# Narrow products of 128 columns in place of 256 half filled with zeros, in a fused attention and feed-forward block

## The diff under test

The scores no longer widen a last piece to 256 columns. In the context products the last key tile of each side is done on the right 128 columns alone, ahead of the last product of the tile before it. For units of the first half of the queries the two parts of a side become one.

```diff
-NSMALL = 256
...
             width = (first_tile(n) + 1) * P
             if width <= QB:
-                return [(0, max(width, NSMALL))]
-            return [(0, QB), (QB, max(width, QB + NSMALL))]
+                return [(0, width)]
+            return [(0, QB), (QB, width)]
...
             left, right = [(0, 0, half - 1), (0, half - 1, 2 * half - 2)], [(1, 0, half), (1, half, 2 * half)]
+            if half < TPB:
+                left, right = [(0, 0, 2)], [(1, 0, 4)]
...
                 c = slice(side * 2 * P, (side + 1) * 2 * P)
+                right = slice((2 * side + 1) * P, (side + 1) * 2 * P)
                 tiles = b * TPB + 2 * side + 2
-                for j in range(j0, j1):
+                for j in range(j0, min(j1, tiles - 1)):
                     at = j + TPB * (1 - b)
                     pe.matmul(CTX[:, c], v_hi[:, j, :], pT_hi[:, at, c], start=(j == 0), stop=False)
                     pe.matmul(CTX[:, c], v_hi[:, j, :], pT_lo[:, at, c], start=False, stop=False)
-                    mm = pe.matmul(CTX[:, c], v_lo[:, j, :], pT_hi[:, at, c], start=False, stop=(j == tiles - 1))
+                    if j == tiles - 2:
+                        pe.matmul(CTX[:, right], v_hi[:, j + 1, :], pT_hi[:, at + 1, right], start=False, stop=False)
+                        pe.matmul(CTX[:, right], v_hi[:, j + 1, :], pT_lo[:, at + 1, right], start=False, stop=False)
+                        pe.matmul(CTX[:, right], v_lo[:, j + 1, :], pT_hi[:, at + 1, right], start=False, stop=False)
+                    mm = pe.matmul(CTX[:, c], v_lo[:, j, :], pT_hi[:, at, c], start=False, stop=(j == tiles - 2))
```

## The computation

```python
q = _dequant_matmul(h, qw_q, scales_q)    # 32 heads of 128; k and v: 8 heads, each used by 4 query heads
scores = jnp.einsum('bhqd,bhkd->bhqk', q, k) / math.sqrt(HD)
causal = jnp.tril(jnp.ones((s, s), dtype=bool))
scores = jnp.where(causal[None, None], scores, jnp.finfo(scores.dtype).min)
attn = jax.nn.softmax(scores.astype(jnp.float32), axis=-1)
ctx = jnp.einsum('bhqk,bhkd->bhqd', attn, v)
x = x + ga * _dequant_matmul(ctx, qw_o, scales_o)
x = x + gb * ffn(modulated_layernorm(x))
```

## Baseline

| what | value |
| --- | --- |
| median of 3 executions | 1245.72 us (1244.03 to 1245.84) |
| the profiled execution: its time, its span | 1246.54 us, 1244.8 us |
| TensorE products busy | 1136.7 us, 91% of the span |
| TensorE weight loads busy | 943.1 us, 76% |
| VectorE, ScalarE, GpSimd busy | 931.1, 617.3, 730.3 us |
| context products of 256 columns (three lines) | 3 x 640, mean 281 to 304 ns of one |
| scores products of 256 columns (three lines) | 3 x 128, mean 279 to 285 ns of one |

### Its profile

How to read it: one execution, slowest core, us unless ns; L and a number is a source line. 1 busy time by engine, 2 the same in 40 slices (tenths; PEclk the granted TensorE clock), 3 DMA queues, 4 the chain that set the end, 5 groups by cost and what they waited for, 6 DMA issues and landing times. The chain is left out here.

```text
span 1244.8 us, 19703 instructions
## 1 busy us (share of the span) xinstructions
PE 1136.7 (91%) x6624; PEld 943.1 (76%) x6624; DVE 931.1 (75%) x1587; ACT 617.3 (50%) x1349; POOL 730.3 (59%) x561
## 2 busy tenths in 40 slices
PE   3679999999999999999999999999987888799997
PEld 3468888788878887888788878887875677688786
DVE  6768877888788788878887888788888867654434
ACT  2346556545655565556555655565554434314221
POOL 2679757855786588658855886587656433211100
PEclk9789999999999999999999999999998989899999
DMA  6213211321131122212221232122243110222222
GB/s 212 67 44 94 78 46 49 80 66 52 46 91 52 51 61 81 56 43 77 77 57 30 77 82 56 42 68 71 61 118 85 40 46 10 86 75 64 66 75 93
DMA packets 46269, 84.80 MB, mean 68 GB/s; under 512 B 7308, under 2 KB 7564, under 8 KB 46172
## 3 DMA queue, kind: packets, MB, share of 16 engines
q1 hardware_dynamic: 46172, 83.55, 23.6%
HBM read 60.33 MB, written 2.23 MB: 50 GB/s over the span
## 5 line engine op out<-in xcount | busy, mean ns | idle before, releaser
L781 ACT CAST pT_hi<-ps 128x512 fp32r<-128x512 f32 (+3 forms) x384 | 173.1, 483 | 255.9 <-PE ps L1286 192.7
L958 DVE TENSOR_TENSOR pT_lo<-ps,pT_hi 128x512 fp32r<-128x512 f32 (+3 forms) x384 | 210.7, 551 | 62.0 <-ACT pT_hi L781 60.3
L786 ACT ACTIVATE probs<-ps,neg_max 128x256 f32<-128x256 f32 (+7 forms) x256 | 192.7, 753 | 53.1 <-DVE neg_max L963 52.6
L911 DVE SCALAR_TENSOR_TENSOR acc<-ps,s_cols,acc 128x512 f32<-128x512 f32 x225 | 165.8, 746 | 64.7 <-PE ps L1360 64.6
L963 DVE TENSOR_REDUCE neg_max<-ps 128x1 f32<-128x256 f32 (+7 forms) x256 | 190.6, 744 | 19.8 <-PE ps L1277 19.7
L1325 PE MATMUL ps<-pT_hi,v_hi 128*128 128x256 f32 x640 | 194.4, 304 | 1.1 <-DVE acc L911 0.2
L1327 PE MATMUL ps<-pT_hi,v_lo 128*128 128x256 f32 x640 | 180.5, 282 | 0.0
L1326 PE MATMUL ps<-pT_lo,v_hi 128*128 128x256 f32 x640 | 180.1, 281 | 0.0
L1286 PE MATMUL ps<-ident,probs 128*128 128x128 f32 x1152 | 171.7, 275 | 4.0 <-DVE pT_lo L958 4.0
L646 POOL TENSOR_TENSOR ctx_lo<-ctx_full,ctx_hi 128x512 fp32r<-128x512 f32 x63 | 81.9, 1300 | 130.0 <-ACT ctx_hi L804 129.8
L928 DVE SCALAR_TENSOR_TENSOR q_raw<-ps,s_cols,q_raw 128x512 f32<-128x512 f32 x192 | 142.7, 743 | 19.4 <-PE ps L1250 18.7
(11 more groups left out here) (194 smaller groups left out, 2455.3 us busy)
## 6 DMA issues: line engine op xcount, KB each, us to landing
w_int<-in_wjobs SPq DMA_DIRECT2D x80, 256.0 KB, 2.6
gates<-q_raw SPq DMA_DIRECT2D x128, 128.0 KB, 2.3
z<-r_scratch SPq DMA_DIRECT2D x63, 256.0 KB, 3.4
raw<-in_ffn SPq DMA_DIRECT2D x28, 384.0 KB, 3.1
k_sined<-k_raw SPq DMA_DIRECT2D x32, 128.0 KB, 2.8
pT_hi_place<-in_x SPq DMA_DIRECT2D x3, 1024.0 KB, 10.0
out<-acc SPq DMA_DIRECT2D x8, 256.0 KB, 3.1
ctx_hi_place<-in_wmod SPq DMA_DIRECT2D x1, 1024.0 KB, 5.5
```

The source lines that it names most:

```text
L781: act.copy(turned_parts(n, j0, nj)[0], chunk_view(n, c, nj)).then_inc(turn_hi, 1)
L786: act.activation(probs_view(n), scores_view(n), ACT.Exp, bias=neg_max[:, n % 2:n % 2 + 1], scale=-1.0, accum_out=row_sum[:, unit % 2, t:t ...
L911: dve.scalar_tensor_tensor(out=out_sums(k), in0=bank, scalar=out_scale(k), in1=out_sums(k), op0=ALU.mult, op1=ALU.add).then_inc(block_summ ...
L958: dve.tensor_tensor(lo, chunk_view(n, c, nj), f32(hi), ALU.subtract).then_inc(turn_lo, 1)
```

## Forecast, written ahead of the run

The prediction took TensorE to bound the kernel in the steady stretch of attention. Narrowing 576 products would save 0 to 5 us, likeliest some 3.5 us, with nothing added, giving 1242 us, range 1235 to 1310.

## Measured

The kernel needs nearly the same time, 0.19% less.

| what | before | after |
| --- | --- | --- |
| median of 11 executions each | 1245.24 us (1244.03 to 1246.69) | 1242.95 us (1241.60 to 1246.78) |
| span of the profiled execution | 1244.8 us | 1241.2 us |
| mask product of the last scores tile begins | 1044.7 us | 1041.2 us |
| TensorE products busy | 1136.7 us | 1126.8 us |
| mean granted clock | 0.978 | 0.978 |

The ratio is 0.9981, with a 95% interval of 0.9973 to 0.9988: 0.19% faster, about 2.3 us, where the columns that went would have been worth some 32 us. The profiled executions differ by 3.6 us, nearly all of it gained by the end of the last scores; a single execution is that uncertain.

What follows compares the result with a forecast made beforehand.

Steps and rivals of the forecast that it cites:

- The bound by weight loads: Narrowed products of 128 columns on TensorE: each waits for its weight load and takes 0.109 to 0.118 us, not about 0.06.
- The rival, that such short products stream at a quarter of the rate: Narrowed products: each costs what 512 columns do, 64 us more, 1310 us; slower by over 0.2% had chance 0.34.
- The term for the saving: 576 products narrowed from 256 to 128 columns: 0 to 0.009 us saved each, 0 to 5 us, likeliest some 3.5 us.
- nothing is added; a split is joined, which moves one other product by a place: Context products in half the units: joining their split adds nothing and only moves one other product; no cost was put on it.
- what its products save goes nearly whole into the time: Steady stretch of attention: TensorE is busy 115.44 of 120 us, so its savings or costs go nearly whole into the time.
- a change within 0.2%: Whole kernel's time: chance 0.28, against 0.38 for faster and 0.34 for slower by over 0.2%.

## Looking back

### Why the prediction was right on the time, and where its steps missed

The main cause of the small gain is that a product of 128 columns waits for the weight load of the next one. The narrowed products follow each other at 0.06, 0.11 and 0.11 us, where they followed at 0.12 before, and the wide product behind them takes 0.17 in place of 0.12. Cutting the context products further, to 64 columns, left the time at 1243.56 us, where the changed kernel takes 1243.6 beside it, with the same 0.11 us between loads.

- The bound by weight loads was forecast, and it held. The prediction had read it before the change from one load that nothing hid (0.11 us to the next load) and from transposes 0.109 us apart. The Trainium skill, page "TensorE: Matmul & The Clock Gate", section "LDWEIGHTS (loading the stationary operand)", puts a load at its columns divided by 1.2 in ns, an estimate of 107 ns for 128; the trace's 0.11 us agrees. The Trainium skill, same page, section "Back-to-back issue gap", says that the spacing of products is set by both load and product, which these traces show, and measured about 81 ns at 128 columns and 131 at 512; here it is 0.11 and 0.23 us, and the measurement decides.
- The rival, that such short products stream at a quarter of the rate and bring 1310 us, did not come about. The first of each three shows a stream of 0.06 us.
- The term for the saving was sized too low. It was put at up to 0.009 us for each of 576 products, 5 us at most, as if each would cost a whole load. The starts show 7.3 us, 0.0127 each. For the 384 context products the size was right: a group of three saves 0.023 us, 0.008 each, since the wide product behind it gives back 0.05 of the 0.06 that the first narrow one saves. The 192 scores products save 0.023 each, 0.068 for a group: the mask product behind them takes 0.04 or 0.07 us to the next start, as before, and gives nothing back.
- The step "nothing is added; a split is joined, which moves one other product by a place" failed. The join puts an output block ahead of the six context products that stood before it, straight behind the transposes, where it waits 0.79 us for VectorE to empty its bank. The join alone, with all products wide, made the kernel 2.7 us slower by the ratio (1.0022, 1.0012 to 1.0031). With the narrow products and the old split of the right side the kernel took 1241.42 us, against 1243.6 for the changed kernel beside it; the intervals of these two overlap, but in the trace the wait was gone.
- The step "what its products save goes nearly whole into the time" held only in part. Where TensorE waits for VectorE anyway, an earlier arrival is a longer wait: 0.67 us became 0.73 at one such place. With the 384 narrow context products left out, 42 us of TensorE's time went and only 27 us of the kernel's (one execution).

So 1242 us was forecast and 1242.95 measured, by a right mechanism and misses that nearly cancel: more was saved than expected, and a part of it was given back by the join and by waits. By the ledger of the traces, 7.3 us less 4.4 us of added waits leaves 2.9 us. That the number fits this closely is in part luck. Of the three outcomes, a change within 0.2% had been given the least chance, 0.28, and it is the one that came, at 0.19%.

### What to carry to other kernels

Before columns that are only zeros are cut, look at the distance between starts and at the start of the next load: a product that is already about as short as its weight load gains almost nothing from fewer columns, while dropping the whole product with its load gains much more. When a change alters how work is cut into parts, look at what was placed between the parts: moving one operation ahead of its filler can cost as much as the narrowing gained. Read savings as distances between starts of neighbours, not as busy time, and check the next wait behind them for what it takes back.

### What the runs showed of the hardware that was not expected

The first short product behind a wide one is cheap, and the bill comes later: with 128 columns the starts were 0.06, 0.11, 0.11 and, for the wide product behind, 0.17 us apart; with 64 columns 0.03, 0.11, 0.11 and 0.21. The sums are 0.45 and 0.46 us, four loads in both. The busy time of a product doesn't show this. This is the list of groups of the changed kernel (busy us in total, mean ns of one):

```profile
L1332 PE MATMUL ps<-pT_hi,v_lo 128*128 128x128 f32 x128 | 35.3, 276 | 0.0
L1331 PE MATMUL ps<-pT_lo,v_hi 128*128 128x128 f32 x128 | 35.2, 275 | 0.0
L1330 PE MATMUL ps<-pT_hi,v_hi 128*128 128x128 f32 x128 | 28.6, 224 | 0.0
```

Two of the three narrow lines have a mean of 275 ns, hardly under the 280 of a wide product, since a product that stands waiting for its weights counts as busy; only the first, at 224 ns, shows the columns that went.
